# Expert layers with stationary weights on 320 packed columns, and the combine weight's root under the square

### Which function is being tuned?

```python
def _L0_ffn_ref(x, Wg, W1, W2):           # x is the layer norm of h
    logits = jnp.einsum('btd,de->bte', x, Wg)
    probs = jax.nn.softmax(logits, axis=-1)
    top_w, top_i = jax.lax.top_k(probs, TOP_K)                     # TOP_K = 2 of E = 8
    top_w = top_w / (jnp.sum(top_w, axis=-1, keepdims=True) + 1e-08)
    oh = jax.nn.one_hot(top_i.reshape(N, TOP_K), E, dtype=x.dtype)
    combine = jnp.sum(oh * top_w.reshape(N, TOP_K)[..., None], axis=1)
    h = jnp.einsum('td,edh->teh', xt, W1)                          # 256 -> 512
    h = jnp.square(jax.nn.relu(h))
    y = jnp.einsum('teh,ehd->ted', h, W2)                          # 512 -> 256
    out = jnp.einsum('te,ted->td', combine, y)

h = _L0_tok_ref(x, ...)                    # five convolutions, rotation, norm: 64 clips x 5 frames x 256
h = h + _L0_attn_ref(_layernorm(h), ...)   # 32 heads
h = h + _L0_ffn_ref(_layernorm(h), L0_ffn_Wg, L0_ffn_W1, L0_ffn_W2)
```

### Which lines change?

- Tokens are packed: up(e) moves 320 columns without padding, and so does the second layer.
- The second layer holds its weights stationary and moves hidden activations: two output halves (m) of four products each, 24 matmuls an expert. All eight experts add into the same two PSUM banks as [dim, token]. `add_residual` first puts h there, by fp32 matmuls against the identity.
- The combine weight is applied before the square, as its root: GpSimd takes the root, VectorE splits it into high and low parts, TensorE turns it to [expert, token] (`turn_roots`), and one matmul an expert (`spread`) copies its row to 128 partitions in PSUM. VectorE multiplies the relu by it (`rise`); for experts 0 and 1 ScalarE takes the relu first, for the others VectorE takes both in one instruction.
- ScalarE makes both the square's high part and the square itself; VectorE subtracts (`low_part`). GpSimd makes the late low parts of the expert weights, which VectorE made before.
- TensorE's order is up(0), up(1), up(2), roots, spreads, down(0), then down(e) and up(e + 2).
- At the end the two sums are copied to SBUF, turned back by TensorE, copied again and stored by three transfers.

```diff
+        hid_hi = sb("hid_hi", [P, 2 * HK, REAL], F32R)
+        hid_lo = sb("hid_lo", [P, 2 * HK, REAL], F32R)
+        relu = sb("relu", [P, 2 * HK, REAL])
+        share = sb("share", [P, 2, REAL])
...
+        def up_at(n):
+            return ps[:, UP_BANK[n % HK], 0:REAL]
+        def share_ps(e):
+            return ps[:, SHARE_BANK[e % 2], 0:REAL]
+        def square_at(n):
+            return up_at(n) if n >= AHEAD * HK else relu[:, n, :]
...
-            def down(e):
-                pe.wait_ge(hid_high, HK * (e + 1))
-                pe.wait_ge(hid_low, HK * (e + 1))
-                if e >= 2:
-                    pe.wait_ge(mixed, STACKS * (e - 1))
-                pe.wait_ge(raw_high, PIECES * (e + 2))
-                pe.wait_ge(raw_low, low_count(e + 1, PIECES, False))
-                pe.wait_ge(raw_low_pool, low_count(e + 1, PIECES, True))
+            def turn_roots():
+                pe.wait_ge(root_split, 2)
+                for s in range(STACKS):
+                    mm = pe.transpose(ps[0:2 * EXPERTS, SHARE_BANK[1], TILE * s:TILE * (s + 1)],
+                                      croot_rl[0:TILE, s, :].bitcast(F32), ident_s[0:TILE, 0:TILE])
+                mm.then_inc(root_turned, 1)
+            def spread(e):
+                pe.wait_ge(spread_ready, 1)
+                if e == 0:
+                    pe.wait_ge(sel_ready, 1)
+                if 2 <= e < 2 + AHEAD:
+                    pe.wait_ge(relu_done, HK * (e - 1))
+                elif e >= 2:
+                    pe.wait_ge(share_out, e - 2 - AHEAD + 1)
+                pe.matmul(share_ps(e), sel_s[0:2 * EXPERTS, e, :], spread_in[0:2 * EXPERTS, 0:REAL],
+                          start=True, stop=True).then_inc(spread_mm, 1)
+            def down(e, m, some=range(HK)):
+                if m == 0:
+                    parts_ready(pe, e, 1)
                 slot = e % SPLIT_SLOTS
-                for s in range(STACKS):
-                    pairs = []
-                    for k in range(HK):
-                        at = KC * HIDDEN + k * DIM
-                        n = HK * (e % 2) + k
-                        pairs.append(((hid_hi[:, n, P * s:P * (s + 1)], hid_lo[:, n, P * s:P * (s + 1)]),
-                                      (exp_hi[:, slot, at:at + DIM], exp_lo[:, slot, at:at + DIM])))
-                    product(pe, down_at(e, s), pairs).then_inc(down_mm, 1)
+                for k in some:
+                    n = HK * e + k
+                    pe.wait_ge(hid_high, n + 1)
+                    pe.wait_ge(hid_low, n + 1)
+                    at = KC * HIDDEN + k * DIM + P * m
+                    w_hi, w_lo = exp_hi[:, slot, at:at + P], exp_lo[:, slot, at:at + P]
+                    x_hi, x_lo = hid_hi[:, n % (2 * HK), 0:REAL], hid_lo[:, n % (2 * HK), 0:REAL]
+                    dst = ps[:, ACC_BANK[m], 0:REAL]
+                    pe.matmul(dst, w_hi, x_hi, start=False, stop=False)
+                    pe.matmul(dst, w_hi, x_lo, start=False, stop=False)
+                    last = (e == EXPERTS - 1 and k == HK - 1)
+                    mm = pe.matmul(dst, w_lo, x_hi, start=False, stop=last)
+                    if k == HK - 1:
+                        mm.then_inc(down_mm, 1)
+            def add_residual():
+                pe.wait_ge(h_ready, 2 * STACKS)
+                for m in range(KC):
+                    pe.matmul(ps[:, ACC_BANK[m], 0:REAL], zeros[:, 0:P], zeros[:, 0:REAL], start=True, stop=False)
+                    for s in range(STACKS):
+                        real = min(GT * Q4, REAL - GT * Q4 * s)
+                        whole = real // GT
+                        at = GT * Q4 * s
+                        pe.matmul(ps[:, ACC_BANK[m], at:at + GT * whole], h[:, s, P * m:P * (m + 1)],
+                                  ident_s.rearrange("p (g t) -> p g t", t=32)[:, 0:whole, 0:GT],
+                                  start=False, stop=False, skip_group_check=True)
+                        if real % GT:
+                            pe.matmul(ps[:, ACC_BANK[m], at + GT * whole:at + real], h[:, s, P * m:P * (m + 1)],
+                                      ident_s[:, 32 * whole:32 * whole + real % GT], start=False, stop=False,
+                                      skip_group_check=True)
+            def turn_out(m):
+                pe.wait_ge(acc_out, m + 1)
+                for i in range(STACKS):
+                    n = min(P, REAL - P * i)
+                    mm = pe.transpose(ps[0:n, FINAL_BANK[i], P * m:P * (m + 1)], acc_s[:, m, P * i:P * i + n], ident_s)
...
             split_ready(STACKS + 2)
-            up(0, 0, 2 * Q4)
+            up(0, 0, 2 * TILE)
             turn(1, 2, TURN_BANK[2])
+            add_residual()
             pe.wait_ge(gate_split, 2)
             gate(0)
             gate(1)
             split_ready(STACKS + 3)
-            up(0, 2 * Q4, GROUPS)
             gate(2)
-            for e in range(EXPERTS):
-                if e + 1 < EXPERTS:
-                    up(e + 1)
-                if e == 1:
-                    pe.wait_ge(g_step, 1)
-                down(e)
+            up(0, 2 * TILE, REAL)
+            up(1)
+            up(2)
+            turn_roots()
+            spread(0)
+            spread(1)
+            down(0, 0)
+            down(0, 1)
+            spread(2)
+            for e in range(1, EXPERTS - 1):
+                down(e, 0)
+                down(e, 1)
+                if e + 2 < EXPERTS:
+                    spread(e + 2)
+                    up(e + 2)
+            down(EXPERTS - 1, 0)
+            down(EXPERTS - 1, 1, range(0, 2))
+            turn_out(0)
+            down(EXPERTS - 1, 1, range(2, HK))
+            turn_out(1)
...
+            act.wait_ge(g_step, 3)
+            act.activation(logit[0:TILE], logit[0:TILE], ACT.Exp).then_inc(g_exp, 1)
+            for n in range(AHEAD * HK):
+                act.wait_ge(up_mm, n + 1)
+                act.activation(relu[:, n, :], up_at(n), ACT.Relu).then_inc(relu_out, 1)
+                if HK <= n < HK + len(late_first):
+                    split(*late_first[n - HK])
             for e in range(EXPERTS):
                 for m in range(HK):
                     n = HK * e + m
-                    act.wait_ge(up_mm, n + 1)
-                    if n >= 2:
-                        act.wait_ge(sq_done, n - 1)
-                        act.wait_ge(hid_high, n - 1)
-                    ahead = TOK if e else 2 * Q4 * GT
-                    if e == 0:
-                        act.activation(relu[:, n % 2, ahead:].rearrange("p (g t) -> p g t", t=GT),
-                                       ps[:, UP_BANK[n % 4], ahead:ahead + P].rearrange("p (g t) -> p g t", t=32)
-                                       [:, 0:GROUPS - 2 * Q4, 0:GT], ACT.Relu)
-                    act.activation(relu[:, n % 2, 0:ahead], ps[:, UP_BANK[n % 4], 0:ahead], ACT.Relu).then_inc(relu_done, 1)
                     act.wait_ge(relu_done, n + 1)
                     if e >= 2:
-                        act.wait_ge(down_mm, STACKS * (e - 1))
-                    if n == 0:
-                        act.wait_ge(pad_zero, 5)
-                    dst = hid_hi[:, n % (2 * HK), :].rearrange("p (g t) -> p g t", t=32)[:, 0:GROUPS, 0:GT]
-                    act.activation(dst, relu[:, n % 2, :].rearrange("p (g t) -> p g t", t=GT), ACT.Square)\
-                       .then_inc(hid_high, 1)
-                if e == 0:
-                    act.wait_ge(g_step, 3)
-                    act.activation(logit[:], logit[:], ACT.Exp).then_inc(g_exp, 1)
-                if e >= 1 and e + 3 <= EXPERTS:
-                    for piece in range(PIECES):
-                        split(e + 3, piece)
+                        act.wait_ge(down_mm, down_done(e - 2))
+                    act.activation(hid_hi[:, n % (2 * HK), :], relu[:, n % (2 * HK), :], ACT.Square).then_inc(hid_high, 1)
+                    act.activation(square_at(n), relu[:, n % (2 * HK), :], ACT.Square).then_inc(sq_done, 1)
+                    for it in late_with(n):
+                        split(*it)
+            for m in range(KC):
+                act.wait_ge(down_mm, down_done(EXPERTS - 1) - KC + m + 1)
+                act.activation(acc_s[:, m, :], ps[:, ACC_BANK[m], 0:REAL], ACT.Copy).then_inc(acc_out, 1)
+            act.wait_ge(final_mm, 2)
+            act.activation(out_s[:, 1, :], ps[:, FINAL_BANK[1], 0:DIM], ACT.Copy).then_inc(final_act, 1)
+            act.wait_ge(final_act, 1)
+            act.dma_start(out_rows[P:2 * P, :], out_s[:, 1, :]).then_inc(stored_act, 16)
...
-            for n in range(HK * EXPERTS):
-                pool.wait_ge(relu_done, n + 1)
-                if n >= 2:
-                    pool.wait_ge(hid_low, n - 1)
-                pool.tensor_tensor(sq[:, n % 2, :], relu[:, n % 2, :], relu[:, n % 2, :], ALU.mult).then_inc(sq_done, 1)
...
+            for j, piece in late_first:
+                split(j, piece)
+            pool.wait_ge(comb_ready, 1)
```

(188 more changed lines are left out.)

54 lines of the change are left out of this document (18 added, 36 removed).

### What did one profiled run look like?

The page is one execution under the profiler, slowest core; times in us unless marked ns, Lnnn a source line. Parts: engine busy times, 40 slices in busy tenths (PEclk is TensorE's granted clock), DMA queues, the critical chain, the costliest instruction groups (busy, mean ns, idle before and its releaser), DMA issues.

```text
span 187.8 us, 5595 instructions
## 1 busy us (share of the span) xinstructions
PE 168.1 (90%) x2332; PEld 144.6 (77%) x2334; DVE 106.1 (57%) x254; ACT 81.8 (44%) x184; POOL 67.7 (36%) x106
## 2 busy tenths in 40 slices
PE   7999999769999896354589999999999999999993
PEld 2387865349998674343469879999999999999992
DVE  3075507660145554557762673488887978886532
ACT  0627233134655454333611000752949567492600
POOL 5000643571011111354861531633335172533712
PEclk9999999999999999555556999669999999999999
DMA  5999204991000016006356000000160000000002
GB/s 143 370 395 382 83 3 117 375 367 35 5 3 5 3 10 221 3 5 229 72 176 207 3 0 2 3 0 0 12 215 0 2 3 0 0 3 2 0 0 70
DMA packets 10557, 16.56 MB, mean 88 GB/s; under 512 B 797, under 2 KB 6403, under 8 KB 10405
## 3 DMA queue, kind: packets, MB, share of 16 engines
q1 hardware_dynamic: 10437, 16.12, 25.6%
q0 software_dynamic: 96, 0.09, 0.2%
HBM read 15.88 MB, written 0.33 MB: 86 GB/s over the span
## 4 chain that ended last, share of the span: by engine, by line
PE 82%; issue 7%; DVE 5%; POOL 3%; ACT 1%; DVEq 0%; POOLq 0%
PE ps L317 20%; PE ps L318 18%; PE ps L319 18%; PE ps L505 4%; PE ps L425 3%; PE ps L409 3%; PE ps L398 3%; PE ps L391 2%; PE ps L533 2%; PE ps L434 2%; POOL rstd L811 2%; PE ps L445 1%; PE ps L554 1%; DVE ssum L1023 1%; POOL prob L846 1%
## 5 line engine op out<-in xcount | busy, mean ns | idle before, releaser
L883 POOL TENSOR_TENSOR sq<-relu 128x330 f32<-128x330 f32 x32 | 26.8, 852 | 36.3 <-ACT relu L768 31.2
L1146 DVE TENSOR_TENSOR hid_lo<-sq,hid_hi 128x330 fp32r<-128x330 f32 x32 | 21.6, 709 | 13.7 <-POOL sq L883 13.7
L317 PE MATMUL ps<-exp_hi,hid_hi 128*128 128x256 f32 x96 | 27.2, 283 | 0.0
L318 PE MATMUL ps<-exp_lo,hid_hi 128*128 128x256 f32 x96 | 27.2, 283 | 0.0
L319 PE MATMUL ps<-exp_hi,hid_lo 128*128 128x256 f32 x96 | 27.2, 283 | 0.0
L317 PE MATMUL ps<-xT_hi,exp_hi 128*128 128x330 f32 (+2 forms) x72 | 23.8, 331 | 0.0
L846 POOL TENSOR_TENSOR prob<-prob,ssum 128x240 f32<-128x240 f32 x12 | 10.4, 871 | 36.7 <-DVE ssum L1027 36.6
L319 PE MATMUL ps<-xT_hi,exp_lo 128*128 128x330 f32 (+2 forms) x72 | 23.6, 328 | 0.0
L734 ACT ACTIVATE exp_hi<-raw 128x512 fp32r<-128x512 f32 x32 | 17.8, 619 | 13.4 <-PE ps L319 13.4
L318 PE MATMUL ps<-xT_lo,exp_hi 128*128 128x330 f32 (+2 forms) x72 | 23.6, 328 | 0.0
L318 PEld LDWEIGHTS ps<-exp_lo,hid_hi 128*128 128x128 f32 x96 | 18.1, 189 | 0.0
(11 more groups left out here) (146 smaller groups left out, 349.4 us busy)
## 6 DMA issues: line engine op xcount, KB each, us to landing
raw<-in_W SPq DMA_DIRECT2D x16, 512.0 KB, 6.2
qkv_raw<-in_w_qkv SPq DMA_DIRECT2D x6, 512.0 KB, 11.1
w_s<-in_w SPq DMA_DIRECT2D x1, 1280.0 KB, 5.8
raw<-in_w_out SPq DMA_DIRECT2D x1, 1024.0 KB
w_s<-in_w SPq DMA_DIRECT2D x1, 640.0 KB, 8.6
rows_s<-in_rows SPq DMA_DIRECT2D x1, 640.0 KB, 9.7
out_tokens<-h SPq DMA_DIRECT2D x7, 30.0 KB
w_s<-in_w SPq DMA_DIRECT2D x1, 192.0 KB, 2.4
```

The source lines that it names most:

```text
L317: pe.matmul(dst, w_hi, x_hi, start=(start and i == 0), stop=False)
L318: pe.matmul(dst, w_hi, x_lo, start=False, stop=False)
L883: pool.tensor_tensor(sq[:, n % 2, :], relu[:, n % 2, :], relu[:, n % 2, :], ALU.mult).then_inc(sq_done, 1)
L1146: dve.tensor_tensor(lo, sq[:, n % 2, :].rearrange("p (g t) -> p g t", t=GT), hi.bitcast(F32), ALU.subtract).then_inc(hid_low, 1)
```

### How fast was the old version?

| what | value |
|---|---|
| median of 3 runs | 188.88 us (187.37 to 190.64) |
| span of the profiled execution (no other time of it is recorded) | 187.8 us |
| TensorE busy, whole span | 168.1 us (90%) |
| VectorE, ScalarE, GpSimd busy, whole span | 106.1, 81.8, 67.7 us |
| 118 to 122 us: granted TensorE clock | 0.58 |
| 122 to 127 us: granted TensorE clock | 0.65 |
| 132 to 185 us: busy TensorE, VectorE, ScalarE, GpSimd, of 53.0 us | 52.66, 38.26, 30.84, 22.24 us |
| 132 to 185 us: granted TensorE clock | 1.00 |

### What happened to the run time?

The changed kernel takes 200.94 us at the median of four runs (197.76 to 202.10) against 188.4 us for the kernel before (187.37 to 190.64, four runs, one more than before the prediction). The profiled execution took 200.04 us, with a span of 198.2 us against 187.8.

What follows compares the result with a forecast made beforehand. TensorE was taken to bound the changed stretch, 115.3 to 184.6 us. Start +5.3, later layers -3.9 and end +1.1 gave +2.5 us; with 0.6 for a possible half clock the forecast was 192.0 us, range 187.5 to 196.0.

Steps and rivals of the forecast that it cites:

- The start: From up(0) to the end of the first second layer: ends near 140.4 us against 135.1, 5.3 us more.
- A half clock: In TensorE's idle stretch before down(0): some chance that idling halves the clock for a while, weighed at 0.6 us.
- The residual's matmuls: On TensorE in the start: the fp32 matmuls that add the residual cost about 1.4 us more.
- Gate, root and split: Making the combine weight's root: about 8 us, hidden behind two first layers.
- the steps behind them: After the roots' turning: copy, spread, multiply, two squares, low part, four times; 5.4 us of idle TensorE counted there.
- The later layers: Seven second and five first layers after the start: 44.5 us plus about 1.0 against 49.4, 3.9 us less.
- six spreads: In the later layers on TensorE: copying the weights adds about 1.0 us in all.
- The end: After the last second layer: a copy, three transposes and another copy replace the mix, about 1.1 us more.
- The way to the other side: Start's bubble under 2 us, up(1)'s throttled stretch covering the chain or vanishing: 186 us; faster by over 2% given 0.13.

### Why was the prediction wrong: the start cost more, and the layers gave back almost nothing?

The forecast was 192.0 us with a range of 187.5 to 196.0; the kernel took 200.94 us against 188.4. Slower was right in direction, and the price was too low. The main cause is the combine weight under the square: with the weight's root, spreads and chain left out and all the rest of the change kept, the time from the first expert's first layer to the end fell from 83.3 to 70.5 us, against 75.5 in the kernel before. Of these 12.8 us, 1.4 are a first stretch at half clock that lasted 3.4 us in that trace instead of 6.8; its length is not shown to hang on the weight (it was 6.8 in the kernel before, and 10.2 with the spreads of the later experts left out). So the weight costs about 11.4 us, and the rest of the change, which then weighs no expert, is a gain of about 3.6.

- **The start, forecast +5.3 us, measured +7.3.** The forecast had TensorE stand between up(2), the third expert's first layer, and down(0), the first expert's second layer. That step was right, and its length nearly so: 5.4 us of idle time forecast, 4.6 measured, from 134.57 to 139.18, with five small matmuls in it. What failed is what came with it. A half clock was weighed at 0.6 us as a chance; in the trace the clock fell to its half level (1.2 GHz) inside the hole, at about 137.1, and stayed there to about 144. The granted clock was 0.58 over down(0), which took 5.77 us instead of the 3.5 that it took at full clock with the weight left out, 2.2 more. In both kernels without the hole (weight left out, or the chain placed earlier) down(0) ran at full clock; in all four traced with it the clock went to half, for 3.4 to 6.8 us. The residual's matmuls took 1.9 us (117.86 to 119.75) for 1.4. So 5.3 - 0.8 + 2.2 + 0.5 gives 7.2. That the hole's length came out near is partly luck, two errors that offset each other. Gate, root and split, put at about 8 us, were to hide behind two first layers; from the end of the gate's matmuls (121.8) they took 13.7 us, to 135.5, because the root took 4.17 us on GpSimd for 120x24 numbers and stood in its order behind two weight splits that waited for ScalarE. So TensorE waited 1.0 us for the roots where the forecast had nothing, and the steps behind them took 3.6 us, for 5.4. With the root ahead of the splits and the turning ahead of up(2), the time from the start of up(0) to the end of down(0) fell by 4.5 us, from 30.07 to 25.6.

- **The later layers, forecast -3.9 us, measured -0.4.** This is the larger mistake: the term of the sum that counted matmuls and 1.0 us for six spreads, and nothing else. The matmuls were even cheaper than forecast, 0.147 apart on 320 columns instead of 0.155. The Trainium skill ("TensorE: Matmul & The Clock Gate", section "Back-to-back issue gap") gives N/2.4 + 2.5 ns for an isolated gap at full clock, by which 136 ns is the estimate at 320 columns; the trace shows 147, so the measured one stands. At 0.147 the 288 matmuls of these twelve layers come to 42.3 us, so 6.8 of the 49.17 measured stand between them, where the forecast had 1.0. A spread, the lone matmul that copies an expert's weights to all partitions, was priced as one more matmul, 0.16 us; without the spreads of the later experts, and with most of their copies on VectorE gone too, a round of one second and one first layer fell from 8.00 to 7.42 us, so one costs 0.58, of which 0.54 show in its own start distance and the slow ones before and after it. And VectorE's order, two multiplies ahead of a low part, held TensorE inside each first layer: with one multiply ahead a round fell to 7.58 us, so that costs 0.42. Together they use up the 0.95 that a round has beside its 48 matmuls (7.05 us), of the 1.1 us that these would have saved on 8.16. Around the first rounds a start gap of 0.83 and one of 0.44 came on top; they too were gone without the later spreads, and the later layers then took 44.6 us in all.

- **The end** came out as forecast: 0.95 us more, for 1.1.

- **The way to the other side**, 186 us with a hole under 2 us because the first half-clock stretch covers the chain or vanishes, did not come: that stretch stayed (6.8 us at 0.50, as before), and the hole was 4.6 us.

- **The 2.6 us ahead of the first expert layer** were in no term and are, for the most part, not shown to belong to the change: in a second trace the kernel before began its experts at 113.96 us instead of 112.29, like the changed ones (113.3 to 114.9). The difference stands in TensorE's idle time among the attention's first products: 6.9 and 8.3 us in the two traces of the kernel before, 9.4 in the changed kernel. So the change costs about 7.8 us from there on (8.6 in a further pair of traces, 84.0 us with one GpSimd copy moved later against 75.4 in the second trace of before), and the ratio of 1.0569 holds some scatter of the early part; the kernel before took 188.4 us in one set of runs and 191.5 to 191.7 in two others.

### What carries over to other kernels?

Before a scale is moved ahead of a product, count the chain that makes it (here gate, root, turning, spread, multiply, squares) and ask which engine's queue each step stands in: behind a full layer on TensorE and two splits on GpSimd it opened a hole of 4.6 us that the same steps placed earlier did not. When matmuls are made fewer, price the round by the distances between starts, with every odd-shaped matmul and every wait between two groups; those took 0.95 of 1.1 us saved a round. A hole on TensorE can be dearer than its length: here the work behind it ran at half clock and took 2.2 us more. How much an earlier chain, one multiply of lead and fewer spreads gain together was not run.

### What did the runs show of the hardware that was not expected?

The power on GpSimd grew with the numbers in a partition: 0.57 us for 128x1 numbers (the norms' roots), 4.17 for 120x24, by these two shapes an estimate of 0.16 us for each further number in a partition ((4.17 - 0.57) / 23), while a subtraction of 128x512 on the same engine took 1.29 us, 2.5 ns each. A lone matmul with a stationary operand of 16 rows between others of 128 rows cost 0.54 us by the starts around it, and 0.58 when it was left out with its copy, against 0.147 for one of its neighbours with as many columns; whether the 16 rows or the change of operands make it so was not tried.
